# A graph layer and a mixture of experts in one kernel: the order of the second sweep changed

**Profiler page.** How to read it: one execution, slowest core, us unless ns; L and a number is a source line. 1 busy time by engine, 2 the same in 40 slices (tenths; PEclk the granted TensorE clock), 3 DMA queues, 4 the chain that set the end, 5 groups by cost and what they waited for, 6 DMA issues and landing times.

```text
span 425.5 us, 7709 instructions
## 1 busy us (share of the span) xinstructions
PE 365.8 (86%) x2714; PEld 237.6 (56%) x2714; DVE 326.2 (77%) x863; ACT 259.6 (61%) x613; POOL 256.0 (60%) x311
## 2 busy tenths in 40 slices
PE   4869988899999999987577799888889888889885
PEld 3536644455565667654335566555667555666552
DVE  5887764866776997966669888888888888888782
ACT  5756827223212849697786867668667767766540
POOL 5824437777777778777778777776555566610000
PEclk9969989899999999999887999999999999999999
DMA  7801117778777765689765677676666665730001
GB/s 239 299 2 43 58 56 225 217 251 252 230 231 239 220 176 164 198 238 353 214 201 158 201 232 225 202 226 185 183 183 192 201 182 169 206 114 26 27 26 50
DMA packets 32455, 75.43 MB, mean 177 GB/s; under 512 B 10888, under 2 KB 10888, under 8 KB 32416
## 3 DMA queue, kind: packets, MB, share of 16 engines
q0 software_dynamic: 17920, 58.73, 47.5%
q1 hardware_dynamic: 14496, 16.20, 11.0%
HBM read 66.53 MB, written 8.39 MB: 176 GB/s over the span
## 4 chain that ended last, share of the span: by engine, by line
PE 56%; DVE 19%; ACT 17%; issue 4%; DMA 2%; SPq 1%; ACTq 0%; DVEq 0%
PE bank L1025 20%; PE bank L1139 20%; ACT ratio_rows L547 10%; PE bank L1096 9%; DVE rows L845 5%; DVE acc L967 2%; PE bank L1195 2%; DVE sharedT L985 2%; DMA acc<-in_x_dram 2%; PE bank L1155 2%; PE bank L1059 1%; PE bank L1223 1%; ACT shareT L618 1%; ACT junk L492 1%; ACT wg_in L645 1%
## 5 line engine op out<-in xcount | busy, mean ns | idle before, releaser
L457 POOL DMA_INDIRECT rows<-h_dram,at_i x224 | 229.3, 1024 | 91.4 <-issue 65.0
L1139 PE MATMUL bank<-rows,wsel 128*128 128x512 f16 x448 | 122.1, 392 | 8.4 <-DVE rows L845 4.3
L1139 PEld LDWEIGHTS bank<-rows,wsel 128*128 128x128 f16 x448 | 59.7, 137 | 46.5 <-issue 9.8
L547 ACT ACTIVATE ratio_rows<-rows,ratio 128x512 f16<-128x512 f16 x128 | 81.4, 710 | 0.0
L1025 PE MATMUL bank<-w2s,sharedT 128*128 128x512 f16 x192 | 44.2, 380 | 25.0 <-DVE sharedT L985 24.0
L1025 PE MATMUL bank<-wgT,xnT 128*128 128x512 f16 x192 | 48.0, 404 | 1.7 <-DVE xnT L750 1.7
L845 DVE TENSOR_TENSOR rows<-rows,ratio_rows 128x2048 f16<-128x2048 f16 x32 | 39.6, 1239 | 11.0 <-ACT ratio_rows L547 11.0
L1025 PE MATMUL bank<-xnT,w1s 128*128 128x128 f16 x768 | 47.1, 223 | 0.0
L1096 PE MATMUL bank<-sort_tiles 128*128 128x192 f16 (+1 forms) x256 | 45.1, 341 | 1.1 <-DVE sort_tiles L781 1.1
L1025 PEld LDWEIGHTS bank<-xnT,w1s 128*128 128x128 f16 x768 | 44.6, 100 | 0.0
L1025 PEld LDWEIGHTS bank<-w2s,sharedT 128*128 128x128 f16 x192 | 17.5, 98 | 46.8 <-DVE sharedT L985 26.5
(11 more groups left out here) (171 smaller groups left out, 565.1 us busy)
## 6 DMA issues: line engine op xcount, KB each, us to landing
out_dram<-result SPq DMA_DIRECT2D x16, 256.0 KB
rows<-h_dram,at_i POOLq DMA_INDIRECT x224, 3.8
acc<-in_x_dram SPq DMA_DIRECT2D x3, 1024.0 KB, 10.6
h_dram<-result SPq DMA_DIRECT2D x8, 256.0 KB, 4.3
h_dram<-sharedT SPq DMA_DIRECT2D x7, 256.0 KB, 3.8
acc<-in_x_dram SPq DMA_DIRECT2D x2, 512.0 KB, 4.0
wg_in<-in_L_gnn_weight_dram SPq DMA_DIRECT2D x1, 1024.0 KB, 8.6
sort_tiles<-in_L_ffn_W_dram SPq DMA_DIRECT2D x4, 256.0 KB, 6.3
```

The lines of the kernel that those rows point to most:

```text
L457: g.indirect_dma_start(row_tile(n, t), None, h_dram[0:EARLY * P if c == ONE else N, :], bass.IndirectOffsetOnAxis(ap=at_i[c][:, b, t:t + 1 ...
L547: last = nc.scalar.activation(ratio_rows[:, k % 2, t, :], row_tile(n, sub * TI + t)[:, 0:D], ACT.Copy, scale=ratio[c][:, b, sub * TI + t:s ...
L1139: last = nc.tensor.matmul(out_ap, left, right, start=(first and t == 0 and i == 0), stop=(t == m - 1 and i == len(terms) - 1))
```

**Timings so far.**

| | us |
|---|---|
| median of 3 runs | 426.51 |
| lowest, highest | 424.16, 431.74 |
| the profiled execution, its own time | 427.24 |
| its span in the profile | 425.5 |
| TensorE matmul busy | 365.8 (86%) |
| VectorE busy | 326.2 (77%) |
| ScalarE busy | 259.6 (61%) |
| GpSimd busy (issuing gathers) | 256.0 (60%) |

**Task.**

```python
def gnn(x, weight, row, col, vals):
    h = einsum('nf,ef->ne', x, weight)
    return segment_sum(vals[:, None] * h[col], row, 2048)

def ffn(x, Wg, bg, W1, b1, W2, b2):
    scores = softmax(x @ Wg + bg)
    combine = ...
    h = gelu(einsum('td,edf->etf', x, W1) + b1[:, None, :])
    out = einsum('etf,efd->etd', h, W2) + b2[:, None, :]
    return einsum('te,etd->td', combine, out)

x = x + gnn(layernorm(x), weight, src, dst, edge_weight)
x = x + ffn(layernorm(x), Wg, bg, W1, b1, W2, b2)
```

**Change tried.** In the second sweep: TensorE transposes the shares ahead of the normalised rows, and spreads them ahead of the second half of the messages. VectorE makes the result behind the low half of the transposed rows, the first fold behind the low half of the shared layer, and selects two blocks ahead, at the end of its turn. ScalarE copies the shares first, and runs gelu ahead of the second scaling. The reciprocal square root has one small operation less. At the seam between the sweeps: dense steps begin at unit 5 and not 6, the conversions of w1 and w2 and of the small weights come earlier, and the first gathers of part `TWO` wait for their slot tile by tile.

```diff
+HALF_MAGIC = MAGIC - float((1 << 30) + (1 << 22))
-HOT_FROM = 6
+HOT_FROM = 5
...
-            return (14, 15, 16)[b] if b < RING[TWO] else NB + b - RING[TWO] + 1
+            return NB + b - RING[TWO] + 1
...
-                wait(g, sums_done, slots_free(n))
+                if c == ONE or b >= RING[c]:
+                    wait(g, sums_done, slots_free(n))
                 for t in range(GT[c]):
+                    if c == TWO and b < RING[c]:
+                        g.wait_ge(sums_done, NB - RING[ONE] + (r * GT[c] + t) // GT[ONE] + 1)
...
-                if u == NB - 1:
+                if u == NB - 2:
                     split_hi(s_small, 96, gws[:, 0, :, :], gw_in[:, :, :])
                     split_hi(s_small, 96, b2s[:, :], b2_in[:, :])
+            split_hi(s_w1, 16 * KD, w1s[:, 0, :, :], w1_in)
             a.wait_ge(ratio_made, 1)
             for sub in range(2):
                 times_ratio(NB, sub)
-            split_hi(s_w1, 16 * KD, w1s[:, 0, :, :], w1_in)
+            split_hi(s_w2, 16, w2s[:, 0, :, :], w2_in)
...
+                if 2 <= p < NB + 2:
+                    a.wait_ge(shareT_moved, d + 1)
+                    nc.scalar.activation(shareT[:, h, :], ...).then_inc(shareT_made, 1)
                 if 1 <= p < NB + 1:
                     a.wait_ge(yT_moved, b + 1)
                     nc.scalar.activation(xnT[:, bh, 0, :, :], ...).then_inc(yT_hi, 1)
-                if 2 <= p < NB + 2:
-                    a.wait_ge(shareT_moved, d + 1)
-                    nc.scalar.activation(shareT[:, h, :], ...).then_inc(shareT_made, 1)
...
                     nc.scalar.activation(tanh_half[:, bh, :], lead[:, bh, :], ACT.Tanh, scale=0.5).then_inc(tanh_done, 1)
+                    a.wait_ge(up_done, b + 1)
+                    for k in range(KF):
+                        last = nc.scalar.activation(hidden[:, bh, k * P:(k + 1) * P], ..., ACT.Gelu, ...)
+                    last.then_inc(hidden_made, 1)
                 if p < NB - 1:
                     times_ratio(n + 1, 1)
                 if p < NB:
                     a.wait_ge(shift_known, p + 1)
                     nc.scalar.activation(xn[:, h, :], acc[:, p, :], ACT.Identity, ...).then_inc(y_made, 1)
-                if p == 0:
-                    split_hi(s_w2, 16, w2s[:, 0, :, :], w2_in)
-                if 1 <= p < NB + 1:
-                    ...
...
-                nc.vector.tensor_scalar(y.bitcast(I32), xv.bitcast(I32), -0.5, MAGIC, ALU.mult, ALU.add)
-                own(nc.vector.tensor_scalar(xv, xv, -0.5, None, ALU.mult))
+                own(nc.vector.tensor_scalar(y.bitcast(I32), xv.bitcast(I32), -0.5, HALF_MAGIC, ALU.mult, ALU.add))
...
+                if u == NB - 1:
+                    low = slice(32, 32 + NE)
+                    split_low(1, ...gws...)
+                    split_low(2, ...b2s...)
+                    split_low(3, w1s[:, 1, :, :], w1_in, w1s[:, 0, :, :])
                 add_messages(u)
...
-                if u == NB - 1:
-                    ...
-            hot_low(NB // TI - 1)
...
             for sub in range(2):
                 fold(NB, sub)
+            select(NB + 1)
...
-                if 3 <= p and p != NB + 1:
-                    finish(p, bh)
-                if p < NB - 1:
-                    select(n + 1)
                 if 1 <= p < NB + 1:
                     ...
+                if 3 <= p and p != NB + 1:
+                    finish(p, bh)
                 if 2 <= p < NB + 2:
                     ...
-                if p < NB - 1:
-                    fold(n + 1, 0)
...
                 if p == NB + 1:
                     finish(p, bh)
+                if p < NB - 1:
+                    fold(n + 1, 0)
                 if p < NB:
 
                     v.wait_ge(squares2_made, p + 1)
-                    own(nc.vector.tensor_scalar(var[:, h:h + 1], squares[:, h:h + 1], 1.0 / D, EPS, ALU.mult, ALU.add))
+                    own(nc.vector.tensor_scalar(var[:, h:h + 1], squares[:, h:h + 1], -0.5 / D, -0.5 * EPS, ALU.mult, ALU.add))
...
                 if p < NB - 1:
                     fold(n + 1, 1)
+                if p < NB - 2:
+                    select(n + 2)
                 if p == 0:
-                    split_low(3, w1s[:, 1, :, :], w1_in, w1s[:, 0, :, :])
                     split_low(4, w2s[:, 1, :, :], w2_in, w2s[:, 0, :, :])
...
                     messages(n, 0, first=False)
+                if 2 <= p < NB + 1:
+                    transpose_shares(d, h)
                 if 1 <= p < NB + 1:
                     ...
                 if 2 <= p < NB + 1:
-                    transpose_shares(d, h)
+                    spread_shares(d, h)
                 if p < NB:
                     messages(n, 1, first=False)
-                if 2 <= p < NB + 1:
-                    spread_shares(d, h)
```

More of the change, by code:

```diff
@@ L611, in _ @@
                 n = p + NB
+                if 2 <= p < NB + 2:
+                    a.wait_ge(shareT_moved, d + 1)
+                    nc.scalar.activation(shareT[:, h, :], bank[SHARE_T][0:STACK, 0:P // 2].bitcast(F16), ACT.Copy)\
+                      .then_inc(shareT_made, 1)
                 if 1 <= p < NB + 1:
@@ L615, in _ @@
                                          ACT.Copy, scale=SC_X).then_inc(yT_hi, 1)
-                if 2 <= p < NB + 2:
-                    a.wait_ge(shareT_moved, d + 1)
-                    nc.scalar.activation(shareT[:, h, :], bank[SHARE_T][0:STACK, 0:P // 2].bitcast(F16), ACT.Copy)\
-                      .then_inc(shareT_made, 1)
                 if p < NB - 1:
@@ L633, in _ @@
                     nc.scalar.activation(tanh_half[:, bh, :], lead[:, bh, :], ACT.Tanh, scale=0.5).then_inc(tanh_done, 1)
+                    a.wait_ge(up_done, b + 1)
+                    for k in range(KF):
+                        last = nc.scalar.activation(hidden[:, bh, k * P:(k + 1) * P], bank[UP][:, k * P:(k + 1) * P],
+                                                    ACT.Gelu, bias=b1_col[:, k:k + 1], scale=1.0 / (SC_X * SC_M))
+                    last.then_inc(hidden_made, 1)
                 if p < NB - 1:
@@ L892, in _ @@
                     places(k)
+                if u == NB - 1:
+                    low = slice(32, 32 + NE)
+                    split_low(1, gws[:, 1, :, :], gw_in[:, :, :], gws[:, 0, :, :])
+                    split_low(2, b2s[low, :], b2_in[low, :], b2s[low, :])
+                    split_low(3, w1s[:, 1, :, :], w1_in, w1s[:, 0, :, :])
                 add_messages(u)
@@ L897, in _ @@
                     make_ratio(TWO)
-                if u == NB - 1:
-                    low = slice(32, 32 + NE)
-                    split_low(1, gws[:, 1, :, :], gw_in[:, :, :], gws[:, 0, :, :])
-                    split_low(2, b2s[low, :], b2_in[low, :], b2s[low, :])
-            hot_low(NB // TI - 1)
             v.wait_ge(sums_read, NB)
```

**Outcome.** Run time went down by 4.5%.

The changed kernel takes 406.27 us (median of 4 runs, 404.37 to 406.81), beside 425.84 us for the kernel before (median of 4 runs, with one more than stood above). The ratio is 0.9545, with a 95% interval of 0.9494 to 0.9596: it is faster by 4.5%. A kernel runs in a slower state in some executions (the one of 431.74 us above), and this ratio is taken without them, so it is not quite the ratio of the two medians.

A forecast was written before the change was run, and what follows sets the result against it. The prediction took the second sweep to be bound by a chain to and fro between TensorE and VectorE. It summed 426.5 - 16 (14 blocks) - 2 (seam) = 408.5 us and predicted 409 us, range 402 to 418.

The forecast's parts named there:

- a chain between TensorE and VectorE: Second sweep's blocks, 12.45 us each: work goes to and fro between both engines, so neither alone sets the time.
- a wait of 1.8 us in a block: Second sweep: TensorE idles ahead of the shared layer's last product until VectorE makes the low half; 1.8 us should go.
- The period would be 11.3 us: Second sweep: time per block falls from 12.45 us to 11.3 us, so 1.15 us less.
- The term: Second sweep: 1.15 us less for each of 14 blocks, with a block taken at 11.3 us; 16 us in all.
- the new loop through gelu: Second sweep: gelu, second scaling, fold, messages; one reason for taking 11.3 us a block, with no size of its own.
- The seam would give back some 2 us: Between the sweeps: dense steps one unit earlier and conversions moved ahead give back some 2 us; TensorE waits 4.29 us there.
- VectorE gets to the low half late because of the late spread, a fold and a select: Second sweep: spread behind second messages (11.9 us of waits), fold and select ahead of the low half make VectorE late.
- The strongest way to the other side: Second sweep: gelu's wait for the up product delays the fold; period 12.4 us or 0.2 more, about 428 us; no separate chance.

**Why the prediction was right, and where its steps were not.**

The main cause of the measured outcome is one move: VectorE's first fold of the next block now stands behind the low half of the shared layer and not ahead of the addition of the messages. Done alone in the kernel before, it took 404.07 us for 425.18, a ratio of 0.9506 (0.9444 to 0.9567) where the full change has 0.9545; undone alone in the changed kernel, in one run, 427.10 us, beside 425.02 for the kernel before. It opened the loop transposes, scaling, fold, addition, low half, down product, transposes, which was 12.5 us long, and TensorE then set the period with its own 10.7 us of work. The other moves together brought nothing that the times show. Of them only the early spread and the earlier dense steps were undone alone; gelu's place, the conversions, the gathers and the place of the result were not.

- *The kernel was bound by a chain between TensorE and VectorE, and a wait of 1.8 us in a block would go.* Right. TensorE's 24.0 us of waits for the low half vanished, and a block, from the second on, came down from 12.42 to 10.72 us, by 1.70 us. The chain ran through ScalarE as well: its scaling of the next block's rows stood between TensorE's transposes and VectorE's fold.
- *The period would be 11.3 us.* The direction was right and the size off. The term allowed 0.7 us over TensorE's 10.6 us of work, for two engines almost without slack and for the new loop through gelu. (The 10.6 was itself a little low: TensorE's 42.65 us of 50 before the change belong to blocks of 12.6 us, not of the mean 12.45, and give 10.7.) In the steady part TensorE was busy 50.00 us of 50 and no handoff showed, since VectorE, busy 47.1 us of 50, had its results ready ahead. The 14 blocks gave 23.8 us and not 16.
- *The seam would give back some 2 us.* Wrong in sign. The first messages of the second sweep were added 6.6 us later, counted from those of the first sweep, and the next block gave back 3.3 us (12.8 to 9.5 us): 1.1 of them also came with the fold moved alone (11.7 us), the rest since the w1 conversion had left it. The step that failed is that a dense step called one unit earlier would be made earlier. The first one was made at 136.5 us, against 137.1 before: its input, the sorted part, was not there sooner. VectorE stood 9.5 us in front of it, with the selections for the next messages behind, and TensorE idled 4.1 us. Starting at unit 5 alone, in the kernel before, made the way from the first messages added to the end 4.0 us longer, and the changed kernel with unit 6 again took 400.85 us, 0.9469 of the kernel before where the full change takes 0.9545 (the two intervals overlap; by the traces, from the same mark, it is 3.6 us shorter). The conversions that were moved ahead show no gain either. From the first messages of the first sweep to those of the seventh block of the second, the changed kernel with unit 6 took 200.9 us, and the kernel before with only the fold moved 200.5 us.
- *VectorE gets to the low half late because of the late spread, a fold and a select.* Only the fold held. With the spread put back alone the kernel took 407.14 us in one run: the 11.9 us of waits for it were nearly all slack of a VectorE that had run ahead and would have waited further on, for the scaled rows. With the fold late and the spread as before they shrank to 3.4 us by themselves. The select did not change its side of the low half at all: "two blocks ahead at the end of the turn" and "one block ahead at the head of the next turn" are the same instruction, and only the making of the result changed places with it.
- *The strongest way to the other side: gelu in front of the second scaling holds the fold back.* It did not come about. ScalarE waited 11.0 us for the up product, but VectorE's folds waited for scaled rows only 1.5 us in two places of the second sweep.

That the time came so near is in part luck, as two misses had opposite signs: the blocks gave 7.8 us more than forecast, and the seam was 3.3 us worse where 2 us better was forecast. With the blocks' miss alone the sum would have been 426.5 - 23.8 - 2 = 400.7 us, just below the range.

The Trainium skill, page "Trainium Architecture — The Big Picture", section "What this means for kernel authors", says that the engines are independent processors, and that a matmul does not hold up a copy on VectorE unless a semaphore stands between them. The trace agrees, seen from the other side: VectorE stopped at 127 us, and TensorE went on for over 8 us, to 135.4 us, until its own semaphore, the one for the selections, was the one missing.

**What to carry to other kernels.**

An operation for the next block, whose input is only just being made, should not stand in an engine's list ahead of what the current block still needs: look at the brackets for a loop that returns to the same engine one block later, and move the link that belongs to the other block. Calling work earlier brings it no earlier if its input is not there; it only turns the engine's lead into a wait for all that stands behind it. Before crediting a wait in a table, ask whether the engine that waits is ahead of the one that sets the period, since such a wait is slack.

**What the runs showed of the hardware.**

A hole in TensorE's work at the seam costs twice, through the granted clock. The windows of the kernel after, from the last matmuls of the first sweep to the first of the second (stretch and length, busy us of TensorE, its weight loads, VectorE, ScalarE and GpSimd, then granted clock, DMA share and GB/s):

```profile
206.00:210.00 4.00, 4.00 (x32) 2.71 (x31) 3.72 (x8) 2.96 (x5) 3.09 (x4) 1.00 1.00 361
210.00:216.80 6.80, 1.53 (x8) 0.56 (x6) 5.57 (x7) 6.80 (x11) 5.58 (x5) 0.86 0.58 168
216.80:223.00 6.20, 6.18 (x18) 2.70 (x19) 2.38 (x4) 2.53 (x4) 4.96 (x5) 0.60 0.59 172
```

After 5.29 us without a matmul the clock stood at 0.60 on average, so mostly at 1.2 GHz, and sixteen message matmuls took 6.07 us. In the steady part eight take 1.73 us at 1.00 (2.4 GHz), so sixteen would take 3.5 us: the hole of 5.3 us costs about 2.6 us more behind it. How much more varies and does not follow the length of the hole: in the other kernels' profiles the same sixteen took 5.3 us after a hole of 2.6, 6.3 after 4.3, 5.5 and 6.1 after 5.3 in two of them, and 5.0 after 7.1 us. The Trainium skill, page "TensorE: Matmul & The Clock Gate", section "What's actually happening", says that the clock is halved after idling and full after work; the trace agrees.

The same clock moves the start of the kernel from one execution to the next. This is not the change's doing: in the stretch from 25 to 35 us, whose instructions are the same in all kernels here, the granted clock was 0.69 in the kernel before, 0.55 after, and 1.00 in the changed kernel with the dense steps from unit 6. Two profiles of one and the same kernel, the one before with only the fold moved, had 0.73 and 1.00 there, and added their first messages at 80.9 and 78.9 us.

```profile
25.00:35.00 10.00, 8.29 (x37) 4.40 (x35) 8.21 (x17) 5.26 (x13) 2.90 (x8) 0.55 0.01 2
```

```profile
25.00:35.00 10.00, 8.49 (x50) 5.23 (x51) 9.93 (x19) 8.11 (x21) 4.52 (x13) 1.00 0.06 23
```

The first of these rows is of the kernel after, the second of the one with unit 6: 37 against 50 matmuls in the same ten microseconds. The first messages were added at 81.5 us in the one and at 78.4 us in the other. Spans of single profiles therefore differ by some 3 us before the change acts, which is why stages and runs are compared from that mark.
